# Each gather of a tile's group waits until the rows of the preceding gather have landed

## The chip, the cores and the metric

The kernel runs on one NeuronCore of one Trainium2 chip. The metric is the device time of one execution in microseconds (us); lower is better. The engines are TensorE (PE, with PEld for its weight loads), VectorE (DVE), ScalarE (ACT), GpSimd (POOL) and SyncE (SP, which here only issues transfers). All transfers run on the core's 16 DMA engines.

## The reference

A recommendation tower. 39 fields have an embedding table each (28 small ones of 1000 or 1250 rows, 8 of 12500 rows, 3 of 125000 rows, all 64 wide). For a batch of 2048 rows each field's embedding is looked up and summed over its 64 elements; all 741 products of two different fields' sums, with 16 dense features beside them, go through a perceptron of 512, 256 and 1 outputs.

```python
e = jnp.stack([tbl_0[ids[:, 0]], ..., tbl_38[ids[:, 38]]], axis=1)   # (2048, 39, 64)
s = jnp.sum(e, axis=-1)
z = s[:, _ROW] * s[:, _COL]                                          # (2048, 741)
h = jnp.concatenate([z, dense_ctx], axis=1)
h = jnp.maximum(h @ W_top1 + b_top1, 0.0)                            # (757, 512)
h = jnp.maximum(h @ W_top2 + b_top2, 0.0)                            # (512, 256)
y = h @ W_top3                                                       # (256, 1)
```

## The kernel before, in words

The batch is cut into 4 chunks of 512 rows, and a chunk into 4 tiles of 128 rows. The fields come by their sums in two ways.

**By table sums.** The 28 small tables, and up to 5 of the 8 middle ones (`SUMMED = (1, 4, 5, 5)`: 1 in chunk 0, 4 in chunk 1, 5 in chunks 2 and 3), are loaded whole by SP in pieces (`load_table`, `load_middle`, four staging buffers), summed once per table row on PE or DVE, and looked up by one-hot matmuls (`look`, `mid_look`), for which SP also broadcasts rows of ids to all partitions (`load_shelves`, `load_mid_shelves`, `load_slots`). These loads are nearly all of the kernel's bytes.

**By gathers.** The other middle fields and the 3 large ones are gathered row by row. POOL issues one indirect DMA for each field and tile: 128 rows of 64 floats, 32 KB, into one slot of `rows`. For the middle fields the group of a tile is `fetch_a` (7 gathers in chunk 0, 4 in chunk 1, 3 in chunks 2 and 3), for the large ones `fetch_b` (3 gathers in every chunk). That makes 16 groups `fetch_a` with 68 gathers and 16 groups `fetch_b` with 48. POOL has nothing else to do but four memsets at the start, and issues the groups in this order:

```python
for c in range(CHUNKS):
    for t in range(TILES):
        fetch_a(c, t)
    for t in range(TILES):
        fetch_b(c, t)
```

`rows` is a ring of 8 tile slots (`ROW_RING`), so it holds two chunks. Before a group of chunk 2 or 3, POOL waits until DVE has summed the slot's rows of two chunks ago (`a_summed`, `b_summed`). The slots 4 to 7 first hold the raw weights `w1`, so the first group of chunk 1 waits for `w1_split`, which DVE counts up.

Every gather of a group counts up the group's semaphore (`rows_a_in[slot]` or `rows_b_in[slot]`) by 16 when its rows have landed. DVE's `sum_a(c, t)` (L582) and `sum_b(c, t)` (L587) wait for the count of the whole group and sum the rows of all its fields in one instruction.

What follows from the sums: `split_a(c)` and `split_b(c)` on DVE cut them into bf16 parts, `turn_a(c)` (PE, L1173) and `turn_b(c)` (PE, L1180) transpose these, ACT copies them to SBUF (`late_a`, `late_b`), `sel` (PE, L1205) selects the two factors of each product, ACT copies one factor, `multiply` (DVE, L616) forms the products z in six tiles k of up to 128 pairs a chunk, and `L1(c, k, x)` (PE, L1226, L1227, L1230), `L2` (L1246 to L1250) and `y` (L1258) are the perceptron. The product tiles 0 to 2 need only small tables, tiles 3 and 4 need `turn_a`, and tile 5 needs `turn_b`.

All engines run their instructions in the order in which they are written out by hand. In DVE's list `sum_a(0, 0)` is the 7th step, ahead of the comparison `hot(0, 1)` and of nearly all of chunk 0's work; the last one, `sum_b(3, 3)`, has behind it `split_b(3)`, three `multiply`, three `z_low` and four `h1_low`. On PE `turn_b(3)` stands ahead of `L1(3, 2, 0)`, so ahead of 16 of the 24 `L1` steps of the last chunk, of its 8 `L2` steps and of its `y`.

Of the kernel before, what the change touches and what calls it, by code (L numbers as in the profile page):

```python
# [34 lines left out]
NE, NA, NB = len(EARLY), len(MIDDLE), len(LARGE)  # L35
# [4 lines left out]
SUMMED = (1, 4, 5, 5)  # L40
# [54 lines left out]
ROW_RING = 2 * TILES  # L95
# [13 lines left out]
def build_tower(nc, ids_rows, ids_cols, dense_rows, early_tabs, mid_tabs, gathered, w1, w2, fconst, bconst, out):  # L109
    with ExitStack() as ctx:  # L110
# [6 lines left out]
        def sem(name):  # L117
            return ctx.enter_context(nc.semaphore(name))
# [73 lines left out]
        rows_a_in = [sem(f"rows_a_in{t}") for t in range(ROW_RING)]  # L192
        rows_b_in = [sem(f"rows_b_in{t}") for t in range(ROW_RING)]
# [71 lines left out]
        def rows_a(c):  # L265
            return 16 * sum(NA - SUMMED[x] for x in range(c % 2, c + 1, 2))

        def rows_b(c):
            return 16 * NB * (c // 2 + 1)
# [150 lines left out]
        @block.gpsimd  # L420
        def _(pool):
            def fetch_a(c, t):
                n = c * TILES + t
                if c == 1 and t == 0:
                    pool.wait_ge(w1_split, KCH - 1)
                if c >= 2:
                    pool.wait_ge(a_summed, n - ROW_RING + 1)
                for i in range(SUMMED[c], NA):
                    pool.indirect_dma_start(rows[:, n % ROW_RING, i, :], None, gathered[i],  # L429
                                            bass.IndirectOffsetOnAxis(ap=idc[:, n, i:i + 1], axis=0)  # L430
                                            ).then_inc(rows_a_in[n % ROW_RING], 16)

            def fetch_b(c, t):
                n = c * TILES + t
                if c >= 2:
                    pool.wait_ge(b_summed, n - ROW_RING + 1)
                for i in range(NA, NL):
                    pool.indirect_dma_start(rows[:, n % ROW_RING, i, :], None, gathered[i],  # L438
                                            bass.IndirectOffsetOnAxis(ap=idc[:, n, i:i + 1], axis=0)
                                            ).then_inc(rows_b_in[n % ROW_RING], 16)  # L440

            pool.memset(tparts[:, :, :], 0.0)
            pool.memset(aparts[:, :, 0:ONE_ROW], 0.0)
            pool.memset(aparts[:, :, ONE_ROW:], 1.0)
            pool.memset(bparts[:, :, :, :], 0.0).then_inc(cleared, 1)
            pool.wait_ge(idc_in, 16)
# [5 lines that stand above are left out]
# [1428 lines left out]
```

## Time and profile before

| | |
|---|---|
| median of 3 runs | 200.41 us (197.41 to 201.11) |
| profiled execution, its own time | 198.33 us |
| its span, first to last instruction | 196.5 us |
| PE busy | 170.8 us, 87% of the span |
| DVE busy | 144.9 us, 74% |
| POOL busy | 119.6 us, 61% |
| ACT busy | 81.1 us, 41% |
| moved by DMA | 43.7 MB, mean 222 GB/s |
| mean granted TensorE clock | 0.974 of full |

The span is what the rows of the trace add up to; 198.33 - 196.5 = 1.8 us lie around it. Matmuls overlap, so PE's busy share reads higher than the work in it.

### The profile page before, as it was taken

To read this page: it belongs to the slowest core of one execution; us is meant where nothing else is said; L and a number is where in the kernel's file an instruction comes from. 1 tells how busy PE (TensorE), PEld (TensorE's weight loads), DVE (VectorE), ACT (ScalarE), POOL (GpSimd) and SP (SyncE) were. 2 spreads that over 40 slices of the span, in tenths; PEclk is the share of its full clock that TensorE was granted. 3 is DMA by queue.
4 is the path that set the end of the run, shared out by engine and by line. 5 is a ranking of instruction groups with operands and counts; after the bars stand their busy time and mean duration, and the time that the engine had idled before them with its cause. 6 is when DMAs were issued, how large, how long until landed. Compare 5 with 4: busy or idle time off the path is not lost.

```text
span 196.5 us, 4373 instructions
## 1 busy us (share of the span) xinstructions
PE 170.8 (87%) x1659; PEld 110.6 (56%) x1659; DVE 144.9 (74%) x384; ACT 81.1 (41%) x144; POOL 119.6 (61%) x124
## 2 busy tenths in 40 slices
PE   0297989689997679999979969999979999999993
PEld 0243433124782247747767645588757657777882
DVE  1305558999698999999988949998789993936140
ACT  0065768998105951165213401543241053534223
POOL 6777787877777777777778778777777600000000
PEclk9999999856999999999999999999999999999999
DMA  6998999991799999986999996111798100000000
GB/s 229 402 333 278 374 400 379 411 349 44 263 401 393 386 366 339 375 334 211 328 389 303 206 323 245 27 23 28 186 242 287 28 5 2 2 0 3 0 0 0
DMA packets 13557, 43.70 MB, mean 222 GB/s; under 512 B 3216, under 2 KB 4256, under 8 KB 13408
## 3 DMA queue, kind: packets, MB, share of 16 engines
q1 hardware_dynamic: 9392, 39.42, 56.5%
q0 software_dynamic: 3712, 3.81, 7.4%
q8 instruction: 13, 0.21, 0.4%
q10 hardware_dynamic: 432, 0.19, 0.4%
q14 instruction: 8, 0.07, 0.1%
HBM read 43.14 MB, written 0.27 MB: 221 GB/s over the span
## 4 chain that ended last, share of the span: by engine, by line
PE 58%; DMA 28%; DVE 7%; ACT 3%; issue 2%; ACTq 0%; SPq 0%; DVEq 0%
PE ph L1226 9%; DMA mid_hots<-shelf_scratch 9%; PE ph L1230 8%; PE ph L1227 8%; DMA stage<-early 6%; DMA stage<-middle 5%; DMA hots<-shelf_scratch 4%; PE ph L1246 4%; PE g L1165 4%; PE ph L1250 4%; PE ph L1247 4%; PE s L1205 4%; DMA bc<-bconst 3%; PE g L1140 3%; PE g L1119 2%
## 5 line engine op out<-in xcount | busy, mean ns | idle before, releaser
L429 POOL DMA_INDIRECT rows<-tab,idc x68 | 68.8, 1012 | 21.5 <-issue 20.4
L438 POOL DMA_INDIRECT rows<-tab,idc x48 | 48.3, 1006 | 14.6 <-issue 14.6
L1226 PE MATMUL ph<-z_hi,w_hi 126*128 126x512 f32 (+1 forms) x96 | 42.1, 439 | 0.0
L1230 PE MATMUL ph<-z_lo,w_hi 126*128 126x512 f32 (+1 forms) x96 | 37.7, 392 | 0.7 <-DVE z_lo L622 0.7
L1227 PE MATMUL ph<-z_hi,w_lo 126*128 126x512 f32 (+1 forms) x96 | 37.8, 394 | 0.0
L536 DVE TENSOR_SCALAR hots<-hots,fc 125x2048 bf16<-125x2048 bf16 x28 | 20.9, 758 | 8.8 <-ACT hots L876 8.4
L563 DVE SCALAR_TENSOR_TENSOR picked<-slot_b,fc,g 128x512 bf16<-128x512 bf16 x28 | 20.3, 738 | 6.2 <-PE g L1140 3.0
L933 ACT ACTIVATE h_hi<-ph 128x512 fp32r<-128x512 f32 x16 | 9.6, 599 | 32.0 <-PE ph L1230 31.3
L1226 PEld LDWEIGHTS ph<-z_hi,w_hi 126*128 126x128 f32 (+1 forms) x96 | 18.2, 189 | 7.0 <-issue 3.9
L927 ACT CAST z_hi<-z 126x512 fp32r<-126x512 f32 (+1 forms) x24 | 14.8, 620 | 17.6 <-DVE z L616 17.5
L616 DVE TENSOR_TENSOR z<-factors,s 126x512 f32<-126x512 f32 (+1 forms) x24 | 15.9, 679 | 7.2 <-ACT factors L916 6.1
L1230 PEld LDWEIGHTS ph<-z_lo,w_hi 126*128 126x128 f32 (+1 forms) x96 | 18.2, 189 | 5.2 <-DVE z_lo L622 1.1
L1119 PE MATMUL ph<-stage,fc 128*32 128x96 f32 (+2 forms) x378 | 10.5, 257 | 11.0 <-DMA bc<-bconst 8.6
L1227 PEld LDWEIGHTS ph<-z_hi,w_lo 126*128 126x128 f32 (+1 forms) x96 | 18.3, 190 | 2.8
L622 DVE TENSOR_TENSOR z_lo<-z,z_hi 126x512 fp32r<-126x512 f32 (+1 forms) x24 | 16.2, 684 | 2.2 <-ACT z_hi L927 2.1
L876 ACT CAST hots<-s 128x512 bf16<-128x512 f32 x28 | 15.2, 595 | 5.1 <-PE s L1102 4.9
L1119 PEld LDWEIGHTS ph<-stage,fc 128*32 128x32 f32 x378 | 8.0, 121 | 15.2 <-issue 10.5
L573 DVE SCALAR_TENSOR_TENSOR mid_picked<-bc,mid_slot,g 128x100 f32<-128x100 bf16 x60 | 15.1, 310 | 1.3 <-PE g L1165 1.3
L505 DVE TENSOR_REDUCE mid_sums<-stage 125x13 f32<-125x832 f32 (+1 forms) x16 | 15.0, 977 | 0.9 <-DMA stage<-middle 0.9
L1246 PE MATMUL ph<-h_hi,w_hi 128*128 128x512 f32 x32 | 14.2, 443 | 0.0
L876 ACT CAST hots<-g 128x512 bf16<-128x512 f32 x16 | 8.9, 587 | 11.9 <-PE g L1102 11.9
L627 DVE SCALAR_TENSOR_TENSOR h_lo<-ph,h_hi 128x512 fp32r<-128x512 f32 x16 | 10.5, 681 | 4.0 <-ACT h_hi L933 4.0
(88 smaller groups left out, 241.4 us busy)
## 6 DMA issues: line engine op xcount, KB each, us to landing
stage<-middle SPq DMA_DIRECT2D x17, 800.0 KB, 8.1
hots<-shelf_scratch SPq DMA_DIRECT2D x17, 512.0 KB, 10.6
stage<-early SPq DMA_DIRECT2D x3, 768.0 KB
stage<-middle SPq DMA_DIRECT2D x3, 750.0 KB, 7.2
stage<-early SPq DMA_DIRECT2D x3, 640.0 KB
rows<-tab,idc POOLq DMA_INDIRECT x116, 5.6
slot_b<-slot_scratch SPq DMA_DIRECT2D x8, 224.0 KB, 12.3
stage<-early SPq DMA_DIRECT2D x3, 512.0 KB
```

The lines of the kernel that those rows point to most:

```text
L429: pool.indirect_dma_start(rows[:, n % ROW_RING, i, :], None, gathered[i], bass.IndirectOffsetOnAxis(ap=idc[:, n, i:i + 1], axis=0)).then_i ...
L438: pool.indirect_dma_start(rows[:, n % ROW_RING, i, :], None, gathered[i], bass.IndirectOffsetOnAxis(ap=idc[:, n, i:i + 1], axis=0)).then_i ...
L536: dve.tensor_scalar(hots[0:SHELVES, u % HOTS, :, :], hots[0:SHELVES, u % HOTS, :, :], fc[0:SHELVES, C_PART:C_PART + 1], None, ALU.is_equal ...
L563: dve.scalar_tensor_tensor(out=picked[:, g, :], in0=slot_b[:, g, :], scalar=fc[:, j:j + 1], in1=bank[:, :], op0=ALU.is_equal, op1=ALU.mult ...
L616: dve.tensor_tensor(z[0:KROWS[k], n % ZS, :], factors[0:KROWS[k], f, :], SEL_BANKS[(at - 1) % 2][0:KROWS[k], :], ALU.mult).then_inc(z_read ...
L622: dve.tensor_tensor(z_lo[0:KROWS[k], n % ZRING, :], z[0:KROWS[k], n % ZS, :], z_hi[0:KROWS[k], n % ZRING, :].bitcast(F32), ALU.subtract).t ...
L876: act.copy(to, bank[:, :]).then_inc(shelf_copied, 1)
L1119: mm = pe.matmul(bank[j * LANE:(j + 1) * LANE, 0:w], band, stage[:, q, (r * 4 + j) * w:(r * 4 + j + 1) * w], start=(x == 0), stop=(x == PA ...
L1226: pe.matmul(ph[m][:, :], hi, z_hi[0:n, zi, :], start=(k == 0), stop=False)
L1227: pe.matmul(ph[m][:, :], lo, z_hi[0:n, zi, :], start=False, stop=False)
L1230: mm = pe.matmul(ph[m][:, :], hi, z_lo[0:n, zi, :], start=False, stop=(k == KCH - 1))
L1246: pe.matmul(ph[m][:, :], hi, h1_hi[:, k, :], start=(k == 0), stop=False)
```

## The change

Inside a group, from its second gather on, POOL first waits until the group's semaphore has the count that it has when all gathers of the group so far have landed. The first gather of a group doesn't wait for the last one of the group before. `rows_a(c - 2)` and `rows_b(c - 2)` are the counts that the slot's earlier chunk left behind (0 in chunks 0 and 1).

```diff
@@ -426,6 +426,8 @@
                 if c >= 2:
                     pool.wait_ge(a_summed, n - ROW_RING + 1)
                 for i in range(SUMMED[c], NA):
+                    if i > SUMMED[c]:
+                        pool.wait_ge(rows_a_in[n % ROW_RING], rows_a(c - 2) + 16 * (i - SUMMED[c]))
                     pool.indirect_dma_start(rows[:, n % ROW_RING, i, :], None, gathered[i],
                                             bass.IndirectOffsetOnAxis(ap=idc[:, n, i:i + 1], axis=0)
                                             ).then_inc(rows_a_in[n % ROW_RING], 16)
@@ -435,6 +437,8 @@
                 if c >= 2:
                     pool.wait_ge(b_summed, n - ROW_RING + 1)
                 for i in range(NA, NL):
+                    if i > NA:
+                        pool.wait_ge(rows_b_in[n % ROW_RING], rows_b(c - 2) + 16 * (i - NA))
                     pool.indirect_dma_start(rows[:, n % ROW_RING, i, :], None, gathered[i],
                                             bass.IndirectOffsetOnAxis(ap=idc[:, n, i:i + 1], axis=0)
                                             ).then_inc(rows_b_in[n % ROW_RING], 16)
```

POOL's instructions before, from the first gather to the first of chunk 2 (L429 is `fetch_a`, L438 `fetch_b`; `x27` means 27 alike in a row; `idc` are the ids):

```order
L429 DMA rows<-tab,idc 128x64 [waits idc_in]
L429 DMA rows<-tab,idc 128x64 x27
L438 DMA rows<-tab,idc 128x64 x12
L429 DMA rows<-tab,idc 128x64 [waits w1_split]
L429 DMA rows<-tab,idc 128x64 x15
L438 DMA rows<-tab,idc 128x64 x12
L429 DMA rows<-tab,idc 128x64 [waits a_summed]
```

POOL's instructions of the changed kernel, from the first gather through chunk 0's `fetch_a` and into its `fetch_b` (here L431 is `fetch_a`, L442 `fetch_b`):

```order
L431 DMA rows<-tab,idc 128x64 [waits idc_in]
L431 DMA rows<-tab,idc 128x64 [waits rows_a_in0] x6
L431 DMA rows<-tab,idc 128x64
L431 DMA rows<-tab,idc 128x64 [waits rows_a_in1] x6
L431 DMA rows<-tab,idc 128x64
L431 DMA rows<-tab,idc 128x64 [waits rows_a_in2] x6
L431 DMA rows<-tab,idc 128x64
L431 DMA rows<-tab,idc 128x64 [waits rows_a_in3] x6
L442 DMA rows<-tab,idc 128x64
L442 DMA rows<-tab,idc 128x64 [waits rows_b_in0] x2
```

Nothing has moved: the same 116 gathers stand in the same order, and now 6 of 7, 3 of 4 or 2 of 3 in a group carry a wait. Over the program that is 4 groups with 6 waits, 4 with 3, 8 with 2 (`fetch_a`) and 16 with 2 (`fetch_b`): 24 + 12 + 16 + 32 = 84 waits, and 32 gathers without one.

DVE's instructions, alike in both kernels, around the first sum of gathered rows (these are the rows of before: the `asum` row is `sum_a(0, 0)`, and `picked` ahead of it is `pick(0, 0)`):

```order
L563 SCALAR_TENSOR_TENSOR picked<-slot_b,fc,g 128x512 [waits looked_up,slot_copied]
L582 TENSOR_REDUCE asum<-rows 128x7 [waits rows_a_in0]
L536 TENSOR_SCALAR hots<-hots,fc 125x2048 [waits shelf_copied]
L478 CAST tparts<-ph 125x8x8 [waits table_summed,cleared]
L480 TENSOR_TENSOR trest<-ph,tparts 125x64 [waits table_calc]
L482 CAST tparts<-trest 125x8x8 [waits table_calc]
L484 TENSOR_TENSOR tparts<-trest,tparts 125x8x8 [waits table_calc]
L549 CAST slot_b<-g 128x512 [waits slot_spread]
```

Nothing has moved here either; the semaphore `rows_a_in0` on which the sum waits is the one that the six new waits read.

## Rows read from the trace of the kernel before

**Rows 1.** The page's part 1: busy time, share of the span, instructions.

```profile
PE 170.8 (87%) x1659; PEld 110.6 (56%) x1659; DVE 144.9 (74%) x384; ACT 81.1 (41%) x144; POOL 119.6 (61%) x124
```

**Rows 2.** Part 4: the chain that ended last, by engine, by line.

```profile
PE 58%; DMA 28%; DVE 7%; ACT 3%; issue 2%; ACTq 0%; SPq 0%; DVEq 0%
PE ph L1226 9%; DMA mid_hots<-shelf_scratch 9%; PE ph L1230 8%; PE ph L1227 8%; DMA stage<-early 6%; DMA stage<-middle 5%; DMA hots<-shelf_scratch 4%; PE ph L1246 4%; PE g L1165 4%; PE ph L1250 4%; PE ph L1247 4%; PE s L1205 4%; DMA bc<-bconst 3%; PE g L1140 3%; PE g L1119 2%
```

**Rows 3.** Part 5, POOL's groups: busy, mean ns | idle before, releaser.

```profile
L429 POOL DMA_INDIRECT rows<-tab,idc x68 | 68.8, 1012 | 21.5 <-issue 20.4
L438 POOL DMA_INDIRECT rows<-tab,idc x48 | 48.3, 1006 | 14.6 <-issue 14.6
```

**Rows 4.** POOL's timeline: start, us, what [idle before <-releaser]; first gathers and last.

```profile
4.07 1.09 POOL L429 DMA_INDIRECT rows<-tab,idc  x1 [1.03 <-DMA idc<-ids_cols]
5.46 0.95 POOL L429 DMA_INDIRECT rows<-tab,idc  x1 [0.30 <-issue]
...
155.17 1.06 POOL L438 DMA_INDIRECT rows<-tab,idc  x1 [0.30 <-issue]
```

**Rows 5.** DVE's timeline: first instruction, first and last four sums of rows.

```profile
3.82 0.20 DVE L468 TENSOR_SCALAR mid_shelf<-idc 128x80 f32<-128x80 int32 x1 [3.82 <-DMA idc<-ids_cols]
...
19.22 0.61 DVE L582 TENSOR_REDUCE asum<-rows 128x7 f32<-128x448 f32 x1
...
168.24 0.35 DVE L587 TENSOR_REDUCE bsum<-rows 128x3 f32<-128x192 f32 x1
...
171.70 0.35 DVE L587 TENSOR_REDUCE bsum<-rows 128x3 f32<-128x192 f32 x1
...
173.01 0.19 DVE L484 TENSOR_TENSOR bparts<-brest,bparts 128x24 bf16<-128x24 f32 x1
```

**Rows 6.** The gathers that started in 20:40 us; the last row is issue to landing.

```profile
L429 POOL DMA_INDIRECT rows<-tab,idc x16: 943/947/1479, 19.3 to 39.6; - x16
DMA to landing us min/median/max: 5.5/5.8/6.3
```

**Rows 7.** The same for the gathers that started in 124:132 us.

```profile
L429 POOL DMA_INDIRECT rows<-tab,idc x6: 947/985/1480, 124.5 to 131.3; - x6
DMA to landing us min/median/max: 2.3/2.5/4.4
```

**Rows 8.** Windows: stretch, length, busy of each engine, PEclk, DMA share, GB/s.

```profile
20.00:40.00 20.00, 16.43 (x236) 6.04 (x224) 15.05 (x28) 16.65 (x32) 15.43 (x16) 0.95 1.02 393
36.00:38.00 2.00, 0.74 (x6) 0.15 (x5) 2.00 (x4) 2.00 (x5) 1.69 (x2) 0.96 1.04 407
38.00:40.00 2.00, 1.41 (x6) 0.25 (x6) 2.00 (x4) 2.00 (x4) 1.39 (x3) 0.50 0.99 390
46.00:48.00 2.00, 1.98 (x6) 0.95 (x5) 2.00 (x4) 2.00 (x5) 1.39 (x3) 0.50 0.09 21
48.00:50.00 2.00, 2.00 (x74) 1.61 (x77) 1.89 (x4) 0.87 (x2) 1.62 (x2) 0.98 0.17 37
124.00:132.00 8.00, 8.00 (x63) 5.79 (x63) 8.00 (x15) 3.48 (x7) 6.17 (x7) 1.00 0.13 27
172.00:196.50 24.50, 21.42 (x113) 16.61 (x111) 7.73 (x17) 8.12 (x14) 0.00 (x0) 1.00 0.00 1
```

**Rows 9.** Part 3, DMA queues: packets, MB, share of 16 engines over the span.

```profile
q1 hardware_dynamic: 9392, 39.42, 56.5%
q0 software_dynamic: 3712, 3.81, 7.4%
```

**Rows 10.** DMA issues: engine, count, KB each, median us from issue to landing.

```profile
rows<-tab,idc POOLq DMA_INDIRECT x116, 5.6
idc<-ids_cols ACTq DMA_DIRECT2D x1, 88.0 KB, 3.1
bc<-bconst ACTq DMA_DIRECT2D x1, 32.0 KB, 6.7
```

**Rows 11.** PE's timeline: turn_b of the last chunk.

```profile
175.25 0.39 PE L1180 MATMUL g<-bc,bparts 128*69 128x128 bf16 x4
```

## The prediction

> **What bounds the kernel now.** I read the page's busy shares first, then the chain that ended last, then POOL's and DVE's own rows. PE is busy 87% of the span and DVE 74% [rows 1]; the chain runs 58% through PE and 28% through transfers [rows 2], and no transfer of gathered rows is named in it. So the gathers are not what ends last. Yet POOL is close to full in its own way. Its two groups, 68 + 48 = 116 gathers, are busy 117 us, and the idle time before them is not waiting for anybody (the releaser is "issue", 0.30 us each) [rows 3, 4]. From the first gather at 4.07 to the last at 155.17 there are 115 intervals in 151.1 us: 1.31 us each [rows 4]. POOL is an engine that issues without a pause for 151 of 196.5 us and still keeps ahead of its consumers: the last gather starts at 155.17, and the sum that needs it starts at 171.70 [rows 5]. With a landing of 2.5 us the rows lie there from about 157.7, so the slack at the end is 14.0 us. That is all the slack there is.
>
> The second thing to read is how long one gather is under way. The landing times come in two kinds. Where the 16 DMA engines are full (share 1.02 in 20:40 us, 393 GB/s) a gather lands 5.5 to 6.3 us after its issue, median 5.8 [rows 6, 8]. Where they are nearly idle (share 0.13 in 124:132) it takes 2.3 to 2.5 us, with one at 4.4 [rows 7, 8]. Over the whole kernel the median is 5.6 [rows 10]. So four or five gathers are in flight at once now, and the change leaves one, or two where a group ends and the next begins.
>
> **The change part by part.** It removes and moves nothing. It adds 84 waits on POOL; 32 gathers, each group's first, keep their present interval.
>
> *The price of one wait.* The interval from a waited gather's predecessor to itself grows from 1.31 us to landing time plus the time that POOL needs to react. No POOL instruction waits for a gather in this trace. The nearest row is the first gather, which waited for the ids: DVE, waiting for the same transfer, started at 3.82 and POOL at 4.07 [rows 4, 5], so I put the reaction at 0.25 us, between 0.1 (as quick as DVE) and the 0.30 of every present gap on top of it, 0.55. A quiet interval is then 2.45 + 0.25 = 2.7 us (2.4 to 3.0), a loaded one 5.75 + 0.25 = 6.0 us. Even the quietest is twice the present 1.31.
>
> The Trainium skill, page "DMA: Bandwidth & Descriptors", section "Anatomy of one DMA — SWDGE (gpsimd) path", gives a transfer issued by GpSimd a fixed cost of about 2.0 us, nearly all of it the wait for the write to be confirmed, plus bytes / 436e3. By that, an estimate of 2.08 us for 32 KB would make 84 waits cheaper by about 31 us in all; the traced landings are longer than it even when nothing else moves, and the sum goes by them.
>
> *How many intervals are quiet.* The bulk transfers of SP take 56.5% of 196.5 us = 111 us of all 16 engines [rows 9], and the change adds none and removes none. Whatever the new span, about 111 us of it are loaded and the rest is quiet. In loaded time the mean interval is (84 x 6.0 + 31 x 1.31) / 115 = 4.74 us, so 111 us hold 23.4 intervals, 17.1 of them waited; the extra over quiet is 17.1 x 3.3 = 56 us. If a lone gather isn't delayed at all by the bulk, the extra is 0; if the bulk comes in short bursts, each delaying the one gather in flight by its whole length, it is at most 111. I take 56: during the first 30 us or so SP can run its loads without DVE's help, as one long loaded stretch, and later loads come up to four pieces at a time.
>
> *Who waits behind it.* Behind a waiting POOL stand only the later gathers, and behind those DVE's sums. DVE works in order: `sum_a(0, 0)` is at 19.22 now [rows 5]; seven gathers in a mostly loaded stretch, 4.07 + 6 waits of 4.5 to 6.0 us + a landing, land at 34 to 45 us. Until then DVE does nothing of what is queued behind, PE runs out at `look(0, 1)`, and SP at the table buffers. The same happens at nearly every later group, because the waited groups come slower than DVE's work between them (152 us from the first to the last sum now, against over 290). In the other direction POOL is never held by DVE: a slot is used again only two chunks later, and `w1_split` stands right behind `sum_a(0, 2)`, 19 gathers ahead of the one that waits for it. So the new stalls of DVE, PE and SP don't add to POOL's chain; POOL's chain replaces theirs.
>
> *The end.* After the last landing: `sum_b(3, 3)` and `split_b(3)`, 171.70 to 173.20 = 1.5 us [rows 5], then `turn_b(3)` at once. Now it starts 2 us after its data because PE is behind [rows 11]; in the changed kernel PE stands waiting for it. From `turn_b` at 175.25 to the end of the span are 21.3 us, so 23 us with the reaction. Against it: that tail ran at full clock (1.00 in 172:196.5), but PE will have been idle before. The one place in this trace with an idle PE (0.74 of 2 us busy, 36:38) is followed by a granted clock of 0.50, the lower level, until about 48 [rows 8]. Ten such microseconds cost at most 5; I add 2, so 25 us (23 to 28). The other gaps of PE lie beside POOL's waits and cost nothing.
>
> *The sum.* Start 4.1; 31 intervals x 1.31 = 40.7; 84 x 2.7 = 226.8; load 56; that puts the start of the last gather at 327.6. Landing 2.5, tail 25: span 355.1. With the 1.8 us outside: 357 us, against 198.33 of the same profiled execution (2 us under the median of 200.41, inside the runs' scatter). That is 1.8 times the time before.
>
> **The rivals.**
>
> *A lone gather passes the bulk unhindered.* The 5.8 us could be mostly the queueing of a gather behind its own predecessors, of which four or five are in flight now. Then one that goes alone keeps its 2.45 us in loaded time as well, and the extra is 0: 357 - 56 = 301 us. For it: all loaded landings in this trace have gathers in flight ahead of them. Against it: a 32 KB transfer from ACT's queue, with only two small ones ahead on it, took 6.7 us beside the first bulk loads, and the intervals of 1.31 us under load show that a gather's own service is short [rows 4, 10]. The Trainium skill's same page, section "Queues, rings and completion order", has each DMA engine go round its queues packet by packet, which would let a lone gather through after about one foreign packet; by that rule the time is this rival's. Chance 0.12.
>
> *Nearly every gather meets a bulk transfer.* With DVE and PE stalled at each group, SP's loads are let go one by one and fall thin over the span, each on a gather in flight, up to the full 111 us: 357 + 55 = 412 us. For it: loads are gated piece by piece. Against it: the first 30 us, and the four buffers. Chance 0.13.
>
> *The waits are hidden after all.* The last rows may land as late as 171.7 without loss. That allows (171.7 - 4.1 - 40.7 - 2.5) / 84 = 1.48 us for a waited interval; from there on the kernel gets slower at 84 us per microsecond. The shortest landing alone is 2.3 [rows 7]. This would give 200 us, also if the waits were met when POOL comes to them, which the counts exclude: each asks for all gathers so far. Chance 0.02.
>
> *Faster.* The gathers' packets take 7.4% of the engines' time [rows 9]. If lone gathers leave the bulk loads undisturbed and the chain's 28% of transfers shrinks by all of that, 198.3 - 14.5 = 184 us. It needs the same waited interval of at most 1.48 us. Chance 0.01.
>
> **How the numbers follow.** The forecast's chance is 0.72. Its unknowns: the quiet interval (2.5 to 3.0: -17 to +25 us), the load (30 to 94 in place of 56: -26 to +38), the tail (-2 to +3). Not all fall on one side, so its own range is about 320 to 405; with the second rival taken in and part of the first I say 315 to 415. All three likely cases are slower by far more than the 2% that a measurement of this kernel can tell from no change: slower 0.97, same 0.02, faster 0.01.
>
> **What would show each step.** Right: idle time before both gather lines of some 84 x 1.7 = 143 us in quiet time and more under load, with "DMA rows" as its releaser; the last gather starting near 328; landings near 2.4 in most windows and 5 to 6 where the DMA share is 1; DVE idle before L582 and L587, released by the rows; POOL's busy time unchanged; transfers of rows as the largest part of the chain; 25 us or so from the last sum to the end. Wrong: loaded landings near 2.4 (first rival, 301), landings of 4 us at a low DMA share (second, 412), a reaction time far from 0.25, POOL held by `a_summed` or `w1_split`, or a PE that stays at the lower clock and becomes the bound between groups.

## The result, and the profile after

| | before | changed |
|---|---|---|
| median | 200.02 us (197.13 to 204.18, 10 runs) | 364.72 us (360.06 to 370.2, 10 runs) |
| ratio | | 1.8335, 95% interval 1.8208 to 1.8462 |
| profiled execution, its span | 198.33, 196.5 us | 360.58, 358.8 us |

Some executions of one and the same kernel take a few per cent longer: the medians here are over all of them, the ratios over the undisturbed ones alone, and two of the profiled executions below are such longer ones, that of two gathers in flight (259.44 us, where the undisturbed take 251.6 to 253.0) and that of the kernel before with its loads cut (197.69, against 193.8 to 195.0).

The change costs 165 us. Both kernels do the same work: in the page of the changed one DVE is busy for the same 145 us as in [rows 1], and POOL even for 5 us less. Busy shares, the chain, and the gathers with the sums that follow them:

```profile
PE 201.9 (56%) x1659; PEld 126.5 (35%) x1659; DVE 145.1 (40%) x384; ACT 81.1 (23%) x144; POOL 114.5 (32%) x124
...
DMA 76%; issue 9%; POOL 8%; PE 5%; DVE 0%; ACT 0%; POOLq 0%
DMA rows<-tab,idc 75%; POOL rows L431 4%; POOL rows L442 4%; PE ph L1230 1%; PE ph L1231 1%; PE ph L1234 1%; DMA idc<-ids_cols 1%; PE ph L1254 1%; PE ph L1250 1%; PE ph L1251 1%; ACT h L945 0%; PE ph L1262 0%; PE s L1209 0%; PE g L1184 0%; DVE bsum L591 0%
...
L431 POOL DMA_INDIRECT rows<-tab,idc x68 | 66.3, 975 | 139.9 <-DMA rows<-tab,idc 134.3
L442 POOL DMA_INDIRECT rows<-tab,idc x48 | 45.7, 953 | 79.5 <-DMA rows<-tab,idc 74.6
L586 DVE TENSOR_REDUCE asum<-rows 128x3 f32<-128x192 f32 (+2 forms) x16 | 7.0, 436 | 106.4 <-DMA rows<-tab,idc 106.4
L591 DVE TENSOR_REDUCE bsum<-rows 128x3 f32<-128x192 f32 x16 | 5.7, 354 | 69.0 <-DMA rows<-tab,idc 69.0
```

The chain had 58% in PE and no gather in it [rows 2]; now 75% of it is the flight of gathered rows. The idle time before the two gather lines was 36.1 us, 35.0 of it "issue" and 1.0 the first gather's wait for the ids [rows 3, 4]; now 208.9 us of it end with rows landing. The two sums of gathered rows never waited before; now they wait 175.4 us.

The chain at the start, in order of time (start us, us, what):

```profile
0.74 3.10 DMA idc<-ids_cols
3.83 0.27 issue
4.11 5.92 DMA rows<-tab,idc
10.02 0.26 issue
10.28 4.50 DMA rows<-tab,idc
14.78 0.26 issue
15.04 5.09 DMA rows<-tab,idc
20.13 0.26 issue
20.39 5.96 DMA rows<-tab,idc
26.34 0.26 issue
26.60 5.73 DMA rows<-tab,idc
32.34 0.26 issue
32.59 4.98 DMA rows<-tab,idc
```

Each landing is followed by 0.26 us in which POOL reacts, and that by the next gather's flight: one chain on one engine. These are the first six gathers, each of which the next one waits for; they fly alone, beside bulk loads, for 5.4 us on average. The seventh starts at 37.83 us, when the first run of loads is over (DMA share 0.06 from 37.8 to 40.3 us), and its rows are summed 2.4 us later. POOL's end (start, us, what [idle before <-releaser]), and the landings late in the run, where the DMA share is 0.07:

```profile
327.83 0.96 POOL L442 DMA_INDIRECT rows<-tab,idc  x1 [0.30 <-issue]
330.54 0.95 POOL L442 DMA_INDIRECT rows<-tab,idc  x1 [1.75 <-DMA rows<-tab,idc]
333.50 0.95 POOL L442 DMA_INDIRECT rows<-tab,idc  x1 [2.02 <-DMA rows<-tab,idc]
```

```profile
L442 POOL DMA_INDIRECT rows<-tab,idc x10: 942/946/957, 307.3 to 327.8; - x10
...
DMA to landing us min/median/max: 2.3/2.4/3.6
```

DVE's first and last sum of gathered rows; in [rows 5] they stood at 19.22 and 171.70 with nothing idle before them:

```profile
40.21 0.62 DVE L586 TENSOR_REDUCE asum<-rows 128x7 f32<-128x448 f32 x1 [21.43 <-DMA rows<-tab,idc]
...
335.85 0.35 DVE L591 TENSOR_REDUCE bsum<-rows 128x3 f32<-128x192 f32 x1 [3.26 <-DMA rows<-tab,idc]
```

The bulk loads of SP, 56.5% of 16 engines over 196.5 us [rows 9], are now

```profile
q1 hardware_dynamic: 9392, 39.42, 31.7%
```

of 358.8 us: 113.7 us against 111.0. The loaded time is what was conserved, as the prediction's working of the load assumed.

### The profile page after: what moved, and what is told of

It reads as the page before. It is cut to its first block, busy times and chain, and to the rows that moved or that the text cites. A ratio compares the mean times of both kernels' runs of the same rounds, so it can differ in the third digit from the quotient of the medians.

```text
span 358.8 us, 4373 instructions
## 1 busy us (share of the span) xinstructions
PE 201.9 (56%) x1659; PEld 126.5 (35%) x1659; DVE 145.1 (40%) x384; ACT 81.1 (23%) x144; POOL 114.5 (32%) x124
## 3 DMA queue, kind: packets, MB, share of 16 engines
q1 hardware_dynamic: 9392, 39.42, 31.7%
## 4 chain that ended last, share of the span: by engine, by line
DMA 76%; issue 9%; POOL 8%; PE 5%; DVE 0%; ACT 0%; POOLq 0%
DMA rows<-tab,idc 75%; POOL rows L431 4%; POOL rows L442 4%; PE ph L1230 1%; PE ph L1231 1%; PE ph L1234 1%; DMA idc<-ids_cols 1%; PE ph L1254 1%; PE ph L1250 1%; PE ph L1251 1%; ACT h L945 0%; PE ph L1262 0%; PE s L1209 0%; PE g L1184 0%; DVE bsum L591 0%
## 5 line engine op out<-in xcount | busy, mean ns | idle before, releaser
L431 POOL DMA_INDIRECT rows<-tab,idc x68 | 66.3, 975 | 139.9 <-DMA rows<-tab,idc 134.3
L442 POOL DMA_INDIRECT rows<-tab,idc x48 | 45.7, 953 | 79.5 <-DMA rows<-tab,idc 74.6
L1230 PE MATMUL ph<-z_hi,w_hi 126*128 126x512 f32 (+1 forms) x96 | 49.9, 520 | 2.6 <-ACT y_sb L952 2.6
L586 DVE TENSOR_REDUCE asum<-rows 128x3 f32<-128x192 f32 (+2 forms) x16 | 7.0, 436 | 106.4 <-DMA rows<-tab,idc 106.4
L1234 PE MATMUL ph<-z_lo,w_hi 126*128 126x512 f32 (+1 forms) x96 | 44.0, 458 | 7.9 <-DVE z_lo L626 7.9
L1231 PE MATMUL ph<-z_hi,w_lo 126*128 126x512 f32 (+1 forms) x96 | 43.8, 456 | 0.0
L1144 PE MATMUL g<-hots,tparts 125*32 125x512 bf16 x112 | 12.5, 459 | 37.7 <-DVE tparts L482 17.1
L591 DVE TENSOR_REDUCE bsum<-rows 128x3 f32<-128x192 f32 x16 | 5.7, 354 | 69.0 <-DMA rows<-tab,idc 69.0
L1209 PE MATMUL s<-s,bc 96*126 96x512 bf16 (+2 forms) x32 | 14.2, 493 | 20.2 <-DVE z L620 20.2
L1169 PE MATMUL g<-mparts,mid_hots 125*128 125x100 bf16 x180 | 10.9, 215 | 19.8 <-DVE mid_picked L577 18.4
L1106 PE MATMUL g<-shelf_h,bc 128*128 128x512 bf16 x20 | 10.7, 582 | 19.5 <-DVE mid_rest L484 11.3
L880 ACT CAST hots<-s 128x512 bf16<-128x512 f32 x28 | 15.2, 595 | 24.8 <-PE s L1106 24.7
L1169 PEld LDWEIGHTS g<-mparts,mid_hots 125*128 125x128 bf16 x180 | 9.3, 101 | 23.2 <-DVE mid_picked L577 19.8
```

The lines of the kernel that those rows point to most:

```text
L880: act.copy(to, bank[:, :]).then_inc(shelf_copied, 1)
L1144: mm = pe.matmul(bank[lane * LANE:(lane + 1) * LANE, :], tparts[0:SHELVES, g * PER_GROUP + lane, :], hots[0:SHELVES, (c * GROUPS + g) % HO ...
L1169: mm = pe.matmul(bank[:, (i - a) * WMID:(i - a + 1) * WMID], mid_hots[0:SHELVES, i, t * P:(t + 1) * P], mparts[0:SHELVES, i, part, :], sta ...
L1230: pe.matmul(ph[m][:, :], hi, z_hi[0:n, zi, :], start=(k == 0), stop=False)
L1231: pe.matmul(ph[m][:, :], lo, z_hi[0:n, zi, :], start=False, stop=False)
L1234: mm = pe.matmul(ph[m][:, :], hi, z_lo[0:n, zi, :], start=False, stop=(k == KCH - 1))
```

## The experiments

Each kernel starts from the changed one unless the text says otherwise. Times are medians. The kernel before, run beside them, stood at 199.8 us for the waits in `fetch_a` only, in `fetch_b` only, in the first group only and for two in flight, and at 199.5 us for the other four. L431 or L429 is the gather of `fetch_a`, L440 or L442 that of `fetch_b`, as the edits shift the lines.

### Waits in fetch_a only

```diff
                 for i in range(NA, NL):
-                    if i > NA:
-                        pool.wait_ge(rows_b_in[n % ROW_RING], rows_b(c - 2) + 16 * (i - NA))
```

> The waits stand in fetch_a only: 52 of the 84. Theory (one chain on POOL of 115 intervals, 1.25 to 1.3 us without a wait, 2.65 us with one in quiet time and about 5.65 us under load, 111 us of bulk load in all, 27 us from the last gather's start to the end of the run): all intervals loaded would be 375 us, all quiet 218 us, so 30% of them are passed under load, the last gather starts near 268 us and the run takes about 295 us. Rival (every wait adds its own 2.15 us to the time before, with no slack in between): 200 + 52 x 2.15 = 312 us. Rival (only the waits of fetch_b, whose sums are nearest to the end, count): near 200 us.

Measured: 317.6 us, ratio 1.592 (1.571 to 1.613). Who waited for the gathers, in us and times, in its trace:

```profile
  POOL rows L431: 151.7, 52
  DVE asum L584: 120.3, 14
  DVE bsum L589: 5.0, 6
```

A waited gather had 151.7 / 52 = 2.92 us of idle time before it, plus the gather's own 0.94: an interval of 3.86 us, where the theory put 30% of 5.65 and 70% of 2.65, that is 3.55. The last gather started at 286.2 us, not 268. The theory's 295 us is 23 us too low; the 52 waits cost 118 us, more even than the 112 us of the rival without slack. The load weighs more per wait here (3.86 - 2.65 = 1.21 us) than in the changed kernel (0.78: 208.9 / 84 + 0.94 = 3.43).

### Waits in fetch_b only

```diff
                 for i in range(SUMMED[c], NA):
-                    if i > SUMMED[c]:
-                        pool.wait_ge(rows_a_in[n % ROW_RING], rows_a(c - 2) + 16 * (i - SUMMED[c]))
```

> The waits stand in fetch_b only: 32 of the 84. Theory (one chain on POOL): all loaded 287 us, all quiet 191 us, 39% passed under load, last gather near 232 us, run about 259 us (252 if the load falls as in the changed kernel). Rival (every wait adds 2.15 us, no slack): 269 us. Rival (only the seven-gather groups of chunk 0, which stand early in DVE's order, count): near 200 us.

Measured: 266.81 us, ratio 1.338 (1.324 to 1.351), between the theory's 259 and the 269 of the rival without slack, and nearer to the rival. The trace:

```profile
  POOL rows L440: 95.9, 32
  DVE bsum L589: 71.2, 15
  DVE asum L584: 6.9, 4
```

An interval of 95.9 / 32 + 0.94 = 3.94 us. The two halves cost 118 + 67 = 185 us apart and 165 us together. So they are less than additive. The trace has the shortfall in the load: what the waited intervals have over 2.65 us is 63 us in the first (52 x 1.21), 41 us in the second (32 x 1.29), but 66 us, not 104, with all 84 (84 x 0.78; taken as a remainder, as in the table further below, it comes to 68). The loaded time is nearly the same in the three (113 us: 35.8%, 42.5% and 31.7% of their spans), so it may be that it can delay only so many gathers; no run tests this by itself.

### Only the first group waits

```diff
-                    if i > SUMMED[c]:
+                    if c == 0 and t == 0 and i > SUMMED[c]:
                         ...
```

and no wait in `fetch_b`.

> Only the six waits of the first group, fetch_a(0, 0), are left. In the changed kernel that group held DVE up until 40.2 us instead of 19.2. Theory A (POOL's chain sets the end): POOL's last gather comes 6 x (5.65 - 1.3) = 26 us later, at about 181 us; less the 14 us of slack the run takes about 200 + 12 = 212 us. Theory B (what counts is how long DVE and all behind it stand still): DVE's 21 us are lost in full, 221 us; less if the table loads that go on meanwhile leave it less to wait for later. Rival C (the early stall is made up later): under 204 us.

Measured: 222.21 us, ratio 1.116 (1.099 to 1.132): theory B. Six waits out of 84 cost 22 us. The end of POOL's program and DVE's first and last sum in this kernel's trace:

```profile
180.35 0.95 POOL L440 DMA_INDIRECT rows<-tab,idc  x1 [0.30 <-issue]
```

```profile
39.90 0.62 DVE L584 TENSOR_REDUCE asum<-rows 128x7 f32<-128x448 f32 x1 [20.72 <-DMA rows<-tab,idc]
...
193.01 0.35 DVE L589 TENSOR_REDUCE bsum<-rows 128x3 f32<-128x192 f32 x1
```

POOL is 25.2 us late at its end (180.35 against 155.17 in [rows 4]), and its last gather still has 10 us of slack before the last sum. But the last sum is 21.3 us late (193.01 against 171.70), and so is the end (span 217.8 against 196.5). The 14 us of slack that the prediction found at the end of POOL's program protect only waits that stand near that end. In front of `sum_a(0, 0)` there is little: the six waits bring the group's seventh gather from 11.7 us to 37.5, 25.8 us late. Its flight is quicker there, 2.4 us, than the 5.5 to 6.3 us of loaded landings [rows 6], so its rows come some 22 us late (an estimate: the trace of before has no landing for that gather). DVE stands still for 20.72 of these, so between 1 and 2 us were absorbed there, and the rest is never made up.

The same row speaks to the rival "faster". Until its first sum DVE depends on table loads, which here share the DMA engines with one gather at a time and not five. It came to the sum at 39.90 - 20.72 = 19.18 us, against 19.22, and in the changed kernel at 40.21 - 21.43 = 18.78; but the kernel of the next section, which changes nothing at the start, starts that sum at 18.6 us. Sparing the bulk loads the gathers in flight gave them nothing that can be told from this scatter.

### Only the last eight waits

```diff
-                    if i > NA:
+                    if c == CHUNKS - 1 and i > NA:
                         ...
```

and no wait in `fetch_a`.

> Only the 8 waits of chunk 3's fetch_b are left, at the very end of POOL's program, where the last gather has 14 us of slack before its sum. Theory (slack first): POOL's last gather starts at about 172 us in place of 155, its rows land near 175, 3.5 us after the sum would want them, of which PE hides 2: 201 to 204 us. Rival (each wait costs its 2.15 us): 217 us. Rival (the end is fully covered): 200 us.

Measured: 201.21 us, ratio 1.0167 (1.0095 to 1.0238). Eight waits at the end cost 1.7% where six at the start cost 11.6%. The trace (start, us, what, idle before):

```profile
148.83 0.94 POOL L440 DMA_INDIRECT rows<-tab,idc  x1 [7.35 <-DMA rows<-tab,idc]
...
173.89 0.94 POOL L440 DMA_INDIRECT rows<-tab,idc  x1 [2.04 <-DMA rows<-tab,idc]
```

```profile
176.30 0.35 DVE L589 TENSOR_REDUCE bsum<-rows 128x3 f32<-128x192 f32 x1 [3.33 <-DMA rows<-tab,idc]
```

POOL's last gather is 18.7 us late, the last sum 4.6 us, the span 2.7 us (199.2). So 14.1 us went into the slack that [rows 4, 5] show at this place, and 1.9 us more into PE's arrears in front of `turn_b(3)`: it starts at 177.95 here, right behind its data, where it started at 175.25, 2 us behind them [rows 5, 11].

### Two gathers in flight

From the kernel before. A second semaphore for each group takes every other gather, and the sums wait for both:

```diff
                 for i in range(SUMMED[c], NA):
+                    j = i - SUMMED[c]
+                    at = (rows_a_odd if j % 2 else rows_a_in)[n % ROW_RING]
+                    if j > 1:
+                        pool.wait_ge(at, rows_a(c - 2, j % 2) + 16 * (j // 2))
                     ...
```

and the like in `fetch_b`.

> Two gathers of a group may be in flight: each waits for the one before the preceding one, by two semaphores a group that take turns. 52 waits. In quiet time two gathers every 2.65 us are as fast as POOL issues them now (2.6 us), so nothing is lost there; under load two take about 5.65 us. Theory (POOL's chain with landing times of the load): all groups loaded would take 280 us, all quiet 150 us; 111 us of load hold 40% of them, the last gather starts near 205 us, the run takes about 230 us. Rival (a wait costs by itself, as POOL must be stopped and started): 200 + 52 x 2 = 300 us. Rival (two in flight are enough, 14 us of slack hide the rest): 200 to 205 us.

Measured: 255.21 us, ratio 1.267 (1.250 to 1.284). Neither 300 nor 205, but 25 us above the theory. POOL's timeline at the start (load) and at its end, and who waited:

```profile
4.27 1.09 POOL L435 DMA_INDIRECT rows<-tab,idc  x1 [1.24 <-DMA idc<-ids_cols]
5.67 0.94 POOL L435 DMA_INDIRECT rows<-tab,idc  x1 [0.31 <-issue]
10.44 0.94 POOL L435 DMA_INDIRECT rows<-tab,idc  x1 [3.83 <-DMA rows<-tab,idc]
11.75 0.94 POOL L435 DMA_INDIRECT rows<-tab,idc  x1 [0.37 <-DMA rows<-tab,idc]
...
226.75 0.94 POOL L448 DMA_INDIRECT rows<-tab,idc  x1 [0.45 <-DMA rows<-tab,idc]
```

```profile
  POOL rows L435: 52.7, 28
  DVE asum L593: 36.2, 10
  POOL rows L448: 32.0, 16
  DVE bsum L599: 29.2, 6
```

A wait costs little by itself: 0.37 and 0.45 us of idle time in these rows, against 0.31 without a wait, and 20 of the 44 gathers that waited for rows have 0.30 to 0.57. The other 24 have 0.9 to 6.9 us, and they are what costs: two in flight hide a quiet landing and not a loaded one. The theory's miss is mainly the load on POOL's own chain: it put the last gather near 205 us, and in this execution of 259.44 us the gather starts at 226.75, 22 of the 29 us by which the execution is over the forecast of 230. DVE's stalls at 16 sums come to 65.4 us.

### One gather in flight throughout

```diff
                 n = c * TILES + t
                 ...
+                if c or t:
+                    p = n - 1 if t else (c - 1) * TILES + TILES - 1
+                    if t:
+                        pool.wait_ge(rows_a_in[p % ROW_RING], rows_a(c))
+                    else:
+                        pool.wait_ge(rows_b_in[p % ROW_RING], rows_b(c - 1))
```

and the like in `fetch_b`, so that a group's first gather waits for the last group's rows.

> The first gather of each group now waits too, for the last group's rows: 115 waits, never two gathers in flight. Theory A (quiet interval 2.65 us each, and a fixed amount for meeting the fixed 39 MB of bulk load, 66 to 70 us): 4.1 + 115 x 2.65 + 68 + 2.4 + 23 + 1.8 = 404 us. Theory B (every waited interval is 3.43 us long, as on the mean of the changed kernel): 4.1 + 115 x 3.43 + 27 = 425 us.

Measured: 430.38 us, ratio 2.182 (2.159 to 2.204): theory B's size, 425. Its page has

```profile
L437 POOL DMA_INDIRECT rows<-tab,idc x68 | 68.9, 1013 | 168.2 <-DMA rows<-tab,idc 153.5
L452 POOL DMA_INDIRECT rows<-tab,idc x48 | 46.1, 960 | 115.1 <-DMA rows<-tab,idc 99.2
```

so 283.3 us idle before 116 gathers, 252.7 of them ended by rows, and a mean interval of about 3.43 us. Over 2.65 that is 115 x 0.78 = 90 us of load, not the 66 us that 84 waits paid. The bulk load isn't a fixed bill. It isn't a fixed charge for each wait either: 1.21 and 1.29 us with 52 and 32 waits, 0.78 with 84 and 115. That the 31 unwaited gathers of the changed kernel shared their delay with the next one would fit; it isn't shown.

### The middle tables' loads cut

In the changed kernel:

```diff
-                sp.dma_start(stage[:, q, 0:e - a], mid_tabs[m][:, a:e]).then_inc(stage_in[q], 16)
+                sp.dma_start(stage[:, q, e - a - 160:e - a], mid_tabs[m][:, e - 160:e]).then_inc(stage_in[q], 16)
```

> The changed kernel with all 84 waits, and with each of the 20 loads of a middle table's piece cut to 160 of its 1500 or 1600 columns (80 KB in place of 800 or 750; the sums of these five tables are then wrong). That takes about 14.2 of the 39.4 MB off SP's queue and changes nothing on POOL, DVE or PE. Theory (a lone gather that meets a bulk load lands late; the load adds 66 us over all waited intervals of the changed kernel, 84 x (3.43 - 2.65)): 36% of the load gone takes 24 us off, about 340 us. Rival (a lone gather passes the load unhindered, and the longer intervals have another cause): unchanged, 365 us.

The same edit in the kernel before:

> The control: the same cut loads of the middle tables in the kernel before, without waits. The chain of before has 5% (10 us) in these transfers. Theory: these 10 us go at most, 190 to 200 us, so a gain of over 20 us in the changed kernel is a matter of its gathers. Rival (the loads themselves hold both kernels up alike): as many us as in the changed kernel.

Measured: 345.83 us with the waits, 194.98 us without (ratio to before 0.983, 0.974 to 0.992). So by the medians the cut is worth 19 us with the waits and 4.5 us without, by the ratios (1.834 to 1.750, and 1 to 0.983) 16.5 and 3.4; 13 to 14 us of it are the gathers'. The pages have, with the waits,

```profile
L431 POOL DMA_INDIRECT rows<-tab,idc x68 | 67.2, 988 | 116.6 <-DMA rows<-tab,idc 110.8
L442 POOL DMA_INDIRECT rows<-tab,idc x48 | 45.8, 954 | 84.9 <-DMA rows<-tab,idc 80.0
```

208.9 - 190.8 = 18.1 us less waiting for rows than in the changed kernel. The rival by which a lone gather passes unhindered falls. The gain is smaller than the 24 us of the theory: of the load that remains (24.8 MB, 22.1% of 342.0 us = 76 us) 47 us fall on the gathers' chain (84 x (190.8 / 84 + 0.94 - 2.65)), 0.62 of it against 66 of 113.7 us, 0.58, in the changed kernel. In the kernel before, all transfers together took 28% of the chain and the middle tables' 5% [rows 2]. The cut is worth little there, as 4.5 us show: the chain of that control is 6% in transfers and 72% in PE, so other work has taken their place.

## Why the prediction was right

The forecast was 357 us with 315 to 415; measured were 364.72 by the median and 360.58 in the profiled execution, against which the sum was made. By its terms, in us:

| term | predicted | in the trace | from |
|---|---|---|---|
| first gather's start | 4.1 | 4.1 | chain |
| 31 plain intervals | 40.7 | 38.8 | 0.30 idle + 0.95 busy each |
| 84 waited, quiet | 226.8 | 222.6 | 84 x 2.65 (landing 2.4, reaction 0.26) |
| load on top | 56 | 68.0 | what is left up to 333.50 |
| landing of the last | 2.5 | 2.35 | 333.50 to 335.85 |
| tail | 25 | 22.95 | 335.85 to 358.8 |
| outside the span | 1.8 | 1.8 | 360.58 - 358.8 |
| sum | 357 | 360.6 | |

- **What bounds the kernel after.** Right: POOL's chain of landings, 75% of the chain.
- **The price of a wait.** Right. The reaction, taken from the one POOL instruction that had waited for a transfer, was put at 0.25 and is 0.26 us. By the Trainium skill, page "DMA: Bandwidth & Descriptors", section "Anatomy of one DMA — SWDGE (gpsimd) path", the same term was estimated 31 us lower; the quiet landings of 2.3 to 2.4 us in the changed kernel are nearer to its 2.08 than the forecast's 2.45 was, and still above it.
- **The load.** Mis-sized: 56 against 68 us. The step took the loaded time as one stretch that holds 17 waited intervals with 3.3 us extra each. In POOL's timeline 38 of the 84 waited intervals are over 2.8 us, by 1.8 us on average over 2.65: the load touches more gathers and each of them less. The share of the 113.7 loaded us that came on top of the chain is 0.60, not 0.50 (56 of 111). The second rival had the direction right and its full 111 us wrong. With more waits the share grew to 0.78 (90 us, one in flight).
- **A lone gather under load.** The first rival, 301 us, is refuted: six lone gathers at the start took 4.5 to 6.0 us. The rule of the Trainium skill that stood beside it (same page, section "Queues, rings and completion order": the engines go round their queues packet by packet) doesn't make a lone gather's landing short here.
- **Who waits behind it.** Right in its parts: `sum_a(0, 0)` at 40.2 us, inside 34 to 45, all 16 `sum_b` and 15 of the 16 `sum_a` waiting, POOL never held by DVE (84 waits for rows, 31 of plain issue, 1 for the ids).
- **The tail.** The 23 us were right, 1.7 us before `turn_b` and 21.3 us behind it; the 2 us added for TensorE's lower clock were not paid. These rows are the window around the last sum, the window behind it, and `turn_b`:

```profile
334.00:338.00 4.00, 3.72 (x15) 2.61 (x14) 1.61 (x8) 0.66 (x2) 0.45 (x1) 0.74 0.04 8
338.00:342.00 4.00, 4.00 (x19) 2.96 (x18) 2.63 (x5) 2.27 (x4) 0.00 (x0) 1.00 0.01 4
```

```profile
337.51 0.39 PE L1184 MATMUL g<-bc,bparts 128*69 128x128 bf16 x4 [0.28 <-DVE bparts L488]
```

- **The slack.** The prediction called the 14 us at the end "all the slack there is" and derived from it that the waits are hidden up to 1.48 us each. That step was wrong, though the sum didn't rest on it: the six waits of the first group, with 26 us of delay and those 14 us behind them, should then have cost 12 us and cost 22. The slack in front of the first sum, 1 to 2 us, decides there.
- **The closeness of the sum.** In part luck: the load was 12 us too small, and plain intervals, quiet waits and tail were together 8 us too large. Against the median of 364.72 the sum is 8 us low.

In place of the slack stands another way to add up. What DVE waits for gathered rows, summed over its two sum lines, is nearly the added span in six of seven kernels, which got 0.87 to 0.97 of it; in the seventh, the last eight waits, only 2.7 of 7.0 us became span:

| kernel (profiled execution) | DVE waits for rows | span added to 196.5 |
|---|---|---|
| changed | 175.4 | 162.3 |
| waits in `fetch_a` | 125.3 | 119.4 |
| waits in `fetch_b` | 78.1 | 70.2 |
| two in flight | 65.4 | 61.1 |
| only the first group | 24.5 | 21.3 |
| only the last eight | 7.0 | 2.7 |
| one in flight | 238.9 | 230.5 |

The rows behind the last line and the fifth (who waited, us, times), one in flight first:

```profile
  DVE asum L596: 140.7, 15
  DVE bsum L601: 98.2, 16
```

```profile
  DVE asum L584: 21.6, 3
  DVE bsum L589: 2.9, 2
```

DVE works through one list and its busy time hardly changed (144.9 and 145.1 us), so new stalls must lengthen the span unless others shrink; 3 to 13 us came back that way. This adds up afterwards what was lost; it doesn't say beforehand how long DVE will wait. Still open is what in the path of a lone gather makes it slow beside the bulk; the runs show that it is, not where it waits.

## What to carry to other kernels

A wait between two transfers of one queue costs the flight time of a transfer, not its issue time. Where the waits are many enough to outrun all slack, multiply their number by (landing + reaction - present interval), with the landing read in quiet and in loaded stretches apart, and the loaded time carried over from the kernel before as so many microseconds, not as a share. How much of the loaded time falls on the chain was the weak term here: 0.36 of it with 32 waits, 0.78 with 115. Slack has to be read in front of each consumer and not once at the end: six waits ahead of an early sum cost 22 us, eight at the end about 3 us. To check such a forecast afterwards, add up what the consumer's engine waits for the rows; if it works from one list in order and the stalls are long, that sum is nearly the added time.

## What the runs showed of the hardware

A 32 KB gather that flies alone beside bulk loads of SP takes 4.5 to 6.0 us to land, 5.4 on average, little less than one with four or five others around it (5.5 to 6.3 us [rows 6]), against 2.3 to 2.4 us in quiet stretches: most of the delay comes with the bulk traffic and not from its own queue, and with a third of the bulk bytes cut away POOL waited 18.1 us less. POOL goes on 0.26 us after the landing in every row of the chain above. And thinning the gathers out didn't measurably speed the bulk loads that DVE needs first: it came to its first sum at 19.2 us, or 18.8, with one gather in flight, and at 19.2 or 18.6 with five.
